# First attention: two of a head's eight key tiles are split into high and low parts by GpSimd

**Profiler page.** How to read it: one execution, slowest core, us unless ns; L and a number is a source line. 1 busy time by engine, 2 the same in 40 slices (tenths; PEclk the granted TensorE clock), 3 DMA queues, 4 the chain that set the end, 5 groups by cost and what they waited for, 6 DMA issues and landing times. The chain is left out here.

```text
span 2548.6 us, 46628 instructions
## 1 busy us (share of the span) xinstructions
PE 2184.2 (86%) x13540; PEld 1880.7 (74%) x13540; DVE 1902.1 (75%) x3480; ACT 1510.5 (59%) x2667; POOL 328.6 (13%) x401
## 2 busy tenths in 40 slices
PE   7599899898996849899989999977978888993787
PEld 6488687786875649889889889876756777772665
DVE  5799899898994567666666666645368888884887
ACT  3399798897993326556556656633356666772121
POOL 1230120200001010000000000004021111111200
PEclk9799999999997859999999999999889999996888
DMA  7621222212116656666655666627554454535100
GB/s 246 217 75 38 71 66 64 55 41 63 40 29 218 228 169 215 217 211 214 214 207 198 217 216 205 216 85 265 184 145 123 110 123 109 124 79 190 50 9 17
DMA packets 228495, 354.71 MB, mean 139 GB/s; under 512 B 79110, under 2 KB 137242, under 8 KB 228300
## 3 DMA queue, kind: packets, MB, share of 16 engines
q1 hardware_dynamic: 211388, 311.10, 38.6%
q0 software_dynamic: 9232, 28.83, 3.4%
q10 hardware_dynamic: 7680, 12.59, 2.0%
HBM read 271.47 MB, written 76.62 MB: 137 GB/s over the span
## 5 line engine op out<-in xcount | busy, mean ns | idle before, releaser
L954 DVE TENSOR_TENSOR a_pt_lo<-a_t,a_pt_hi 128x512 fp32r<-128x512 f32 x768 | 502.9, 688 | 77.0 <-ACT a_pt_hi L866 64.2
L866 ACT ACTIVATE a_pt_hi<-a_t 128x512 fp32r<-128x512 f32 x768 | 432.3, 598 | 186.0 <-PE a_t L788 151.4
L788 PE MATMUL a_t<-a_ident,a_p 128*128 128x128 f32 x3072 | 433.0, 279 | 28.9 <-DVE a_pt_lo L954 27.7
L859 ACT ACTIVATE a_p<-a_s,a_nmax 128x1024 f32<-128x1024 f32 x384 | 428.4, 1115 | 44.8 <-DVE a_nmax L946 35.0
L788 PEld LDWEIGHTS a_t<-a_ident,a_p 128*128 128x128 f32 x3072 | 359.7, 142 | 116.1 <-DVE a_pt_lo L954 44.2
L1893 DVE TENSOR_TENSOR e_w_lo<-e_raw,e_w_hi 128x1024 fp32r<-128x1024 f32 x276 | 325.5, 1231 | 38.5 <-ACT e_w_hi L1788 38.3
L801 PE MATMUL a_o<-a_pt_hi,a_vz 128*128 128x512 f32 x768 | 340.6, 444 | 7.7 <-issue 6.1
L946 DVE CUSTOM_DVE_ANT_0 a_s<-a_s,a_bias 128x1024 f32<-128x1024 f32 x256 | 314.0, 1227 | 5.7 <-PE a_s L777 4.2
L777 PE MATMUL a_s<-a_ks,a_qs 128*128 128x512 f32 x768 | 270.7, 408 | 44.3 <-DMA a_ks<-k0s 20.7
L802 PE MATMUL a_o<-a_pt_lo,a_vz 128*128 128x512 f32 x768 | 305.2, 397 | 0.0
L1788 ACT ACTIVATE e_w_hi<-e_raw 128x1024 fp32r<-128x1024 f32 x276 | 274.8, 1084 | 21.3 <-PE e_l L1683 12.3
(11 more groups left out here) (378 smaller groups left out, 4146.2 us busy)
## 6 DMA issues: line engine op xcount, KB each, us to landing
e_raw<-in_L_ffn_W_dram SPq DMA_DIRECT2D x276, 512.0 KB, 5.5
a_ks<-k1s SPq DMA_DIRECT2D x64, 256.0 KB
a_ks<-k0s SPq DMA_DIRECT2D x192, 64.0 KB
k1s<-r_k_hi SPq DMA_DIRECT2D x8, 1024.0 KB, 4.3
k1s<-r_k_lo SPq DMA_DIRECT2D x8, 1024.0 KB, 7.1
v1s<-g_v_st SPq DMA_DIRECT2D x8, 1024.0 KB, 5.6
a_qs<-q1s SPq DMA_DIRECT2D x64, 128.0 KB
a_kl<-k1s SPq DMA_DIRECT2D x32, 256.0 KB
```

The costliest lines, as they stand in the source:

```text
L788: ins = pe.transpose(t_ps[t % 2][:, u * P:(u + 1) * P], p[j % NP][:, u, t * P:(t + 1) * P], ident[:])
L859: act.activation(p[j % NP][:, t, :], s_ps[t % 2][:], ACT.Exp, bias=nmax[:, jb, t:t + 1], scale=-1.0, accum_out=sums[:, jb, t:t + 1]).then_ ...
L866: act.activation(pt_hi[t % NB4][:], t_ps[t % 2][:], ACT.Copy).then_inc(hi_moved.sem, 1)
L954: dve.tensor_tensor(pt_lo[t % NB4][:], t_ps[t % 2][:], pt_hi[t % NB4][:].bitcast(F32), ALU.subtract).then_inc(lo_moved.sem, 1)
```

**Old kernel.**

| what | value |
|---|---|
| median of the timed runs | 2553.97 us |
| profiled execution, its own time | 2550.36 us |
| its span | 2548.6 us |
| busy over the span: PE, DVE, ACT, POOL | 2184.2, 1902.1, 1510.5, 328.6 us |
| busy in 500 to 600 us: PE, DVE, ACT, POOL | 98.97, 98.72, 93.24, 5.81 us |
| granted clock in 500 to 600 us | 1.00 of full speed |

**Computes.**

```python
scores = jnp.einsum('bhqd,bhkd->bhqk', query, key) * scale
scores = jnp.where(mask == 0, -jnp.inf, scores)
attn = jax.nn.softmax(scores, axis=-1)
out = jnp.einsum('bhqk,bhkd->bhqd', attn, value)
```

**Change tried.** In the first attention key tiles 3 (TX) and 5 (TY) are split in another way. For tile 3 ScalarE makes pt_hi and then a second, unrounded copy, raw_x, and GpSimd subtracts from that; VectorE has no part in it. For tile 5 VectorE copies the turned tile to raw_y, ScalarE has no part, and GpSimd makes pt_hi and then pt_lo. TensorE's waits follow the new makers. GpSimd's other work is cut up and put behind these two in each head. The second attention has TX = TY = 8, and so no such tile.

```diff
--- before.py
+++ after.py
@@ -513,6 +513,9 @@
         p = [sp.sb(f"p{i}", [P, QT, CTX]) for i in range(NP)]
         pt_hi = [sp.sb(f"pt_hi{i}", [P, NT], F32R) for i in range(NB4)]
         pt_lo = [sp.sb(f"pt_lo{i}", [P, NT], F32R) for i in range(NB4)]
+        TX, TY = (3, 5) if per_query else (KT, KT)
+        PA, PV = KT - (TY < KT), KT - (TX < KT)
+        raw_x, raw_y = (sp.sb("raw_x", [P, NT]), sp.sb("raw_y", [P, NT])) if per_query else (None, None)
         nmax, sums = sp.sb("nmax", [P, heads, QT]), sp.sb("sums", [P, heads, QT])
         dn, tot = sp.sb("dn", [P, CH, QT]), sp.sb("tot", [P, CH, QT])
         wcols, rcols = sp.sb("wcols", [P, QT, R]), sp.sb("rcols", [P, QT, P], F32R)
@@ -563,6 +566,7 @@
         turned = Count(sp.sem("turned"), NP * KT)
         hi_moved = Count(sp.sem("hi_moved"), 2)
         lo_moved = Count(sp.sem("lo_moved"), 2)
+        pool_moved, y_hi_ready = Count(sp.sem("pool_moved"), 2), sp.sem("y_hi_ready")
         weighed = Count(sp.sem("weighed"), 2 * KT * group)
         o_copied = Count(sp.sem("o_copied"), 1)
         cols = Count(sp.sem("cols"), COLS)
@@ -578,6 +582,14 @@
         MADE = 14 if null else 8
         block = sp.block()
 
+        def act_moves(h, t):
+
+            return h * PA + t - (t > TY)
+
+        def dve_moves(h, t):
+
+            return h * PV + t - (t > TX)
+
         def end_at(j, t):
 
             if j > 0 and j % CH == CH - 1:
@@ -617,14 +629,30 @@
                     pool.dma_start(m_raw[n % 2][:], LATER["mask0"][n // QT, (n % QT) * P:(n % QT + 1) * P, :]
                                    ).then_inc(m_loaded[n % 2], 16)
 
-            def make_bias(n):
-                b, t = n // QT, n % QT
-                pool.wait_ge(m_loaded[n % 2], 16 * ((n - QT) // 2 + 1))
-                pool.wait_ge(bias_loaded[t], 16 * b)
-                pool.tensor_scalar(m_bias[:, t, :], m_raw[n % 2][:], 0.0, BIG, ALU.is_equal, ALU.mult
-                                   ).then_inc(m_made, 1)
-                pool.wait_ge(m_made, n + 1)
-                load_mask(n + 2)
+            def make_bias(n, part):
+                b, t, cols = n // QT, n % QT, slice(part * (CTX // 4), (part + 1) * (CTX // 4))
+                if part == 0:
+                    pool.wait_ge(m_loaded[n % 2], 16 * ((n - QT) // 2 + 1))
+                    pool.wait_ge(bias_loaded[t], 16 * b)
+                ins = pool.tensor_scalar(m_bias[:, t, cols], m_raw[n % 2][:, cols], 0.0, BIG, ALU.is_equal, ALU.mult)
+                if part == 3:
+                    ins.then_inc(m_made, 1)
+                    pool.wait_ge(m_made, n + 1)
+                    load_mask(n + 2)
+
+            def low_x(h):
+                hi_moved.wait(pool, act_moves(h, TX) + 1)
+                weighed.wait(pool, h * KT + TX - NB4 + 1)
+                pool.tensor_tensor(pt_lo[TX % NB4][:], raw_x[:], pt_hi[TX % NB4][:].bitcast(F32), ALU.subtract
+                                   ).then_inc(pool_moved.sem, 1)
+
+            def split_y(h):
+                lo_moved.wait(pool, dve_moves(h, TY) + 1)
+                weighed.wait(pool, h * KT + TY - NB4 + 1)
+                pool.tensor_copy(pt_hi[TY % NB4][:], raw_y[:]).then_inc(y_hi_ready, 1)
+                pool.wait_ge(y_hi_ready, h + 1)
+                pool.tensor_tensor(pt_lo[TY % NB4][:], raw_y[:], pt_hi[TY % NB4][:].bitcast(F32), ALU.subtract
+                                   ).then_inc(pool_moved.sem, 1)
 
             v_split.start(pool)
             if per_query:
@@ -692,15 +720,17 @@
                     ins.then_inc(v_split.sem, 1)
 
             if per_query:
+                pool_moved.start(pool)
                 split_v(0, 0)
-                for b in range(B):
-                    for g in range(1, groups):
-                        split_v(b, g)
-                        if g == 1 and b + 1 < B:
-                            for t in range(QT):
-                                make_bias((b + 1) * QT + t)
-                    if b + 1 < B:
-                        split_v(b + 1, 0)
+                for h in range(B * heads):
+                    b, j = h // heads, h % heads
+                    low_x(h)
+                    split_y(h)
+                    if h % group == 2 and h + group < B * heads:
+                        split_v((h + group) // heads, (h + group) % heads // group)
+                    if b + 1 < B and 1 <= j <= 2 * QT:
+                        for part in range(2):
+                            make_bias((b + 1) * QT + (j - 1) // 2, 2 * ((j - 1) % 2) + part)
             else:
                 with pool.Fori(0, B) as b:
                     for g in range(groups):
@@ -783,7 +813,11 @@
                 h = b * heads + j
                 if t == 0:
                     exped.wait(pe, h * QT + QT)
-                lo_moved.wait(pe, h * KT + t - 1)
+                before, old = (h, t - 2) if t >= 2 else (h - 1, t - 2 + KT)
+                if old == TX:
+                    hi_moved.wait(pe, act_moves(before, old) + 1)
+                else:
+                    lo_moved.wait(pe, dve_moves(before, old) + 1)
                 for u in range(QT):
                     ins = pe.transpose(t_ps[t % 2][:, u * P:(u + 1) * P], p[j % NP][:, u, t * P:(t + 1) * P], ident[:])
                 ins.then_inc(turned.sem, 1)
@@ -797,7 +831,10 @@
                     v_split.wait(pe, (b * groups + g + 1) * group)
                     o_copied.wait(pe, b * groups + g)
                 first, last = t == 0 and e == 0, t == KT - 1 and e == group - 1
-                lo_moved.wait(pe, h * KT + t + 1)
+                if t in (TX, TY):
+                    pool_moved.wait(pe, h * 2 + (t == TY) + 1)
+                else:
+                    lo_moved.wait(pe, dve_moves(h, t) + 1)
                 pe.matmul(o_ps[:], vz[i][:, t, e, :], pt_hi[t % NB4][:], start=first, stop=False)
                 pe.matmul(o_ps[:], vz[i][:, t, e, :], pt_lo[t % NB4][:], start=False, stop=last
                           ).then_inc(weighed.sem, 1)
@@ -860,10 +897,17 @@
                                accum_out=sums[:, jb, t:t + 1]).then_inc(exped.sem, 1)
 
             def move(b, j, t):
-                n = (b * heads + j) * KT + t
+                h = b * heads + j
+                n = h * KT + t
+                if t == TY:
+                    return
                 turned.wait(act, n + 1)
                 weighed.wait(act, n - NB4 + 1)
-                act.activation(pt_hi[t % NB4][:], t_ps[t % 2][:], ACT.Copy).then_inc(hi_moved.sem, 1)
+                ins = act.activation(pt_hi[t % NB4][:], t_ps[t % 2][:], ACT.Copy)
+                if t == TX:
+                    pool_moved.wait(act, h * 2 - 1)
+                    ins = act.activation(raw_x[:], t_ps[t % 2][:], ACT.Copy)
+                ins.then_inc(hi_moved.sem, 1)
 
             def copy_o(b, g):
                 k = b * groups + g
@@ -948,8 +992,16 @@
                                          nmax[:, jb, t:t + 1]).then_inc(maxed.sem, 1)
 
             def move(b, j, t):
-                n = (b * heads + j) * KT + t
-                hi_moved.wait(dve, n + 1)
+                h = b * heads + j
+                n = h * KT + t
+                if t == TX:
+                    return
+                if t == TY:
+                    turned.wait(dve, n + 1)
+                    pool_moved.wait(dve, h * 2)
+                    dve.tensor_copy(raw_y[:], t_ps[t % 2][:]).then_inc(lo_moved.sem, 1)
+                    return
+                hi_moved.wait(dve, act_moves(h, t) + 1)
                 weighed.wait(dve, n - NB4 + 1)
                 dve.tensor_tensor(pt_lo[t % NB4][:], t_ps[t % 2][:], pt_hi[t % NB4][:].bitcast(F32), ALU.subtract
                                   ).then_inc(lo_moved.sem, 1)
```

**After the run.** Change in run time: +2.5%.

The changed kernel took 2615.2 us (median of 4 runs, 2613.81 to 2621.22) where the kernel before took 2551.69 us in the same session: a ratio of 1.0252, 95% interval 1.0229 to 1.0276, about 63.5 us longer. Its profiled execution took 2614.09 us, with a span of 2612.4 us.

The account below looks back on a forecast made before the run. VectorE paced the kernel, TensorE nearly full; GpSimd's latency would make TensorE stand. Delays of 1.0 + 0.3 us less part of 0.6 us gave about +0.8 us a head, +51 us over 64 heads: 2605 us, range 2560 to 2650.

Parts of the forecast that it names:

- The pace before: Before the change VectorE sets the pace, 2.34 us a pair of key tiles, 9.36 us a head; TensorE nearly as full.
- GpSimd's times: On 512 columns GpSimd takes about 1.2 us for a subtraction and 0.7 us for a copy.
- The wait of about 1 us for tile 5: GpSimd's tile 5 parts come 4.2 us after the pair's turn, against 3.2, so TensorE stands about 1 us a head.
- ScalarE's third copy, +0.3 us: In the pair of tiles 3 and 4, VectorE's move of tile 4 waits for ScalarE's third copy; some 0.3 us later.
- Tile 3 just in time: GpSimd's part of tile 3 should be ready just in time for its product.
- The slack: VectorE had some 0.6 us in hand before the scores; part of it comes off each head's 1.0 + 0.3 us.
- All 64 heads alike: Each of the 64 heads pays about +0.8 us, +51 us in all.
- The way to a faster kernel: VectorE copies tile 5 early, GpSimd is in time, TensorE's pace gives 2528 us; faster by over 0.3%: chance 0.11.

**Why the prediction was right, and where it erred.**

The main cause: TensorE, which has hardly any time to spare, stands until GpSimd has finished tile 5, about 1.0 us in most heads. With all of GpSimd's work kept but nobody waiting for that tile (its product took the parts of tile 1 instead), the kernel took 2567.77 us (ratio 1.0059) where the change took 2615.2 us (ratio 1.0252). Most of the rest is ScalarE's additional copy: with tile 3 alone given to GpSimd the ratio was 1.0040. A plain head below is one away from the changes of batch; it took 9.36 us before and 10.67 us after.

**The pace before: right.** The prediction took VectorE as the pacemaker at 2.34 us for a pair of key tiles and TensorE as nearly as full. VectorE's saving of 0.6 us a head bought nothing, because it came in the pair of tiles 3 and 4, where ScalarE had got a copy more and VectorE then waited for it: with tile 3 alone given to GpSimd the kernel took 2561.19 us, 0.4% longer (1.0024 to 1.0056), and a plain head 9.73 us for 9.36.

**GpSimd's times: right.** Forecast were 1.2 us for a subtraction of 512 columns and 0.7 us for a copy; measured were 1.27 and 0.61 us. The Trainium skill, "GPSIMD Engine Reference", section 3, measures a two-input operation at 1.96 times VectorE's time; here it is 1.27 us against VectorE's 0.685 us with one operand in PSUM, 1.85 times, so the trace about agrees.

**The wait of about 1 us for tile 5: right.** VectorE's copy, GpSimd's two operations and the handovers make one chain, 608.30 to 611.06, and the product came 1.01 us later than the old rhythm would have it. It was there unchanged with tile 5 alone at GpSimd (2606.74 us, ratio 1.0196). With tile 6 in its place, whose product comes later in the pair, the pair was 0.36 us shorter and the kernel took 2592.34 us.

**ScalarE's third copy, +0.3 us: right.** That pair takes 2.63 us for 2.34. VectorE idles 0.74 us for ScalarE, and the next turn waits for VectorE.

**Tile 3 just in time: right in the changed kernel.** GpSimd's part of it ended 0.40 us before its product. The margin is thin: with nobody waiting for tile 5 the heads are shorter, and in five of them that product stood for GpSimd, about 0.55 us each.

**The slack: wrong.** This is the step that failed. The prediction took a part of "some 0.6 us" that VectorE had in hand before the scores off the sum, and came to +0.8 us a head; a plain head lost 1.31 us, as much as both delays together. VectorE did have its 0.6 us (in the kernel before the scores lay ready for 0.62 us), which is why its minimum waits only 0.52 us for the scores that came 1.01 us late. But TensorE works through its list in order and had hardly anything to recover with: the pair after the wait took 2.29 us for 2.34. With tile 5 alone at GpSimd it was the same, 1.03 us a plain head for a wait of 1.01 us. The slack of an engine behind the one that stands gives nothing back when the one that stands is full.

**All 64 heads alike: wrong, the other way.** Three stretches of twelve heads lost 1.33 us a head and the last eleven 1.21 us a head, 61.3 us together; the sixteen others, at the start and at the changes of batch, lost 5.5 us together. The first attention lost 66.8 us and the whole profiled execution 63.8 us; where the 3.0 us came back is open. So the forecast of 51 us takes too little for a plain head (0.8 for 1.31 us) and counts all 64 heads as plain where about 48 are. The two errors partly cancel: the forecast held by its range, not by its sum.

**The way to a faster kernel: it fell.** GpSimd in time and a head at TensorE's own pace, 2528 us, would have needed VectorE's copy of tile 5 about 1 us earlier. VectorE's list puts that copy behind a minimum, which started at 607.16 us, and the copy started at 608.30.

**No contention.** GpSimd's busy time in the span rose from 328.6 to 535.3 us, and the operations of the others did not become slower: VectorE's subtraction took 688 ns before and 685 ns after, ScalarE's copy 598 ns in both. The Trainium skill, "GPSIMD Engine Reference", section "Key points", names contention with VectorE's instructions "in a 2-port perf mode or with two SBUF inputs"; VectorE's subtraction here reads one operand from PSUM and one from SBUF, so it is neither, and in the trace it isn't slowed.

**What to carry to other kernels.**

Before work is moved to an idle engine, lay the whole chain of handovers against the moment when its result is wanted: in a software pipeline with a fixed order, an engine that is 6% busy can still be too late. Time saved on an engine counts only where that engine is the one waited for; a copy made for the helper (here ScalarE's second copy of tile 3) can take it back. Before giving a stall a discount, ask which engine stands: if that one is full, the stall goes into the time in full. And count the rounds that run at the plain rhythm (here about 48 of 64), since the others may hide it.

**What the runs showed of the hardware.**

- VectorE's plain copy of 512 fp32 columns from PSUM takes 685 ns, as long as its subtraction of a second tile (685 ns). So turning the one into the other saves nothing here. The Trainium skill, "VectorE: DVE Perf Modes", section "Why PSUM operands drop a tier", says that an fp32 operand in PSUM keeps VectorE at its 1x rate; the trace fits this, as the copy is no faster than the subtraction.
- GpSimd's handovers are short in the head shown above: 0.06 us from VectorE's copy to GpSimd's (608.99 to 609.05), 0.08 us between its own two dependent operations, 0.06 us from GpSimd's subtraction to TensorE's product.
- GpSimd makes the mask of 256 columns in 1074 ns, and in the kernel before it made 1024 columns in 3637 ns. So cut in four it costs 4.3 us, about 0.7 us more.
